# An attention and ternary feed-forward block on eight cores: value products taken one place later, and the start of the last stage laid out anew

### Which function is being tuned?

```python
def layernorm(x):
    return (x - mean(x)) / sqrt(var(x) + 1e-5)

def attention(x):
    q = x @ Wq.T + bq
    k = x @ Wk.T + bk
    v = x @ Wv.T + bv
    return softmax(q @ k.T / 32) @ v

def bitlinear(x, W, b):
    w_scale = clip(mean(abs(W)), 1e-5)
    Wq = clip(round(W / w_scale), -1, 1) * w_scale
    x_scale = clip(max(abs(x), axis=-1), 1e-5)
    xq = clip(round(x * 127 / x_scale), -128, 127) * x_scale / 127
    return xq @ Wq.T + b

x = x + layernorm(attention(layernorm(x)))
x = x + layernorm(bitlinear(gelu(bitlinear(x, W1, b1)), W2, b2))
```

### What does the change do?

The fourth value batch of slot s - 2 now runs where the first batch of slot s - 1 ran, and the first three batches of slot s - 1 stand each one place later, so that the third stands behind the last B strip. VectorE's additions into `z` follow the same order. In slots of the second half of the key groups, three of four key transposes are issued behind the first probability transpose of the slot instead of ahead of it. The query sums for the second pass are made at the start of a slot, one slot later; the scaling of `z` between the passes is done by GpSimd, with the inverse still from VectorE. The Wv load is cut in eight and issued in slots 119 to 122, the b1 load in two; the projection of tile 0 is done in slot 126 and its normalisation in slot 127, and the order behind the last slot is changed. The buffers of the last stage lie in other places, and x is loaded straight into the buffer of the residual.

```diff
-        w2b = at("w2b", [P, 4, E], F8, offset=r_v + 9 * 4096)
-        wv_bf = at("wv_bf", [P, 8, E], BF16, offset=r_v)
-        b1b = at("b1b", [P, H], F32, offset=r_v + 4 * 4096)
-        zt = at("zt", [P, 2, 8, P], BF16, offset=r_x)
-        xr = at("xr", [P, 2, E], F32)
-        xqt = at("xqt", [P, 2, 8, P], F16)
+        w2b = at("w2b", [P, 4, E], F8, offset=r_k1 + 24576)
+        wv_bf = at("wv_bf", [P, 8, E], BF16, offset=r_x)
+        b1lo = at("b1lo", [P, 2048], F32, offset=r_v)
+        zt = at("zt", [P, 2, 8, P], BF16)
+        xqb = at("xqb", [P, 2, E], F16)
+        b1hi = at("b1hi", [P, 2048], F32)
...
+                def normal(p):
+
+                    eng.wait_ge(d_fs, p + 1)
+                    if p:
+                        eng.wait_ge(s_zn, 32 * p)
+                    eng.wait_ge(d_z, 4 * (60 + p) + 4)
+                    for a in range(2):
+                        eng.tensor_scalar(out=zn[:, a, :], in0=z[:, 2 * p + a, :],
+                                          scalar1=fs[:, a:a + 1], scalar2=None,
+                                          op0=ALU.mult).then_inc(g_zn, 1)
...
+                    if 119 <= s < 123:
+                        eng.wait_ge(d_wo, 32)
+                        for i in range(2 * (s - 119), 2 * (s - 119) + 2):
+                            eng.dma_start(out=wv_bf[:, i, :],
+                                          in_=wvt[i * P:(i + 1) * P, :]).then_inc(s_wv, 16)
+                    if s == 125:
                         eng.wait_ge(p_pv, 4 * 124)
-                        eng.dma_start(out=wv_bf[:], in_=wvt.rearrange(
-                            "(c p) m -> p c m", p=P)).then_inc(s_wv, 16)
+                        eng.dma_start(out=b1lo[:], in_=b1_in[0:2048].partition_broadcast(
+                            P)).then_inc(s_b[0], 16)
...
+                def first_projection(half):
+
+                    hs_ = slice(half * 512, half * 512 + 512)
+                    eng.matmul(bank[7][:], ones_b[:], bv2[:, hs_], start=True, stop=False)
+                    for e in range(8):
+                        mm = eng.matmul(bank[7][:], zt[:, 0, e, :], wv_bf[:, e, hs_],
+                                        start=False, stop=(e == 7))
+                    mm.then_inc(p_j0, 1)
...
                     strip(D, p, 4, lambda i: tt[:, 0, i, :], True).then_inc(p_m5, 1)
-                    if s:
-                        values(s - 1, 0)
+                    if s >= 2:
+                        values(s - 2, 3)
                     eng.wait_ge(a_t1, s + 1)
                     strip(A, p, 1, lambda i: kk[:, 4 + i, lo], False).then_inc(p_m2, 1)
                     if p == 0:
                     eng.wait_ge(a_t4, s + 1)
                     strip(D, p, 6, lambda i: kk[:, 4 + i, hi], False).then_inc(p_m3, 1)
                     if s:
-                        values(s - 1, 1)
+                        values(s - 1, 0)
                     eng.wait_ge(a_t2, s + 1)
                     if p == 0:
                         eng.wait_ge(g_t, 16 * g + 15)
                     strip(B, p, 2, lambda i: kk[:, i, hi], False).then_inc(p_m7, 1)
                     if s:
-                        values(s - 1, 2)
+                        values(s - 1, 1)
+                    if s == 126:
+                        eng.wait_ge(d_wsc, 1)
+                        eng.wait_ge(s_wv, 128)
+                        eng.wait_ge(s_zt[0], 16)
+                        first_projection(0)
                     eng.wait_ge(d_c22, s + 1)
                     if p == 0:
                         eng.wait_ge(g_t, 16 * g + 16)
                     strip(B, p, 3, lambda i: tt[:, 2, i, :], False).then_inc(p_m4, 1)
                     if s:
-                        values(s - 1, 3)
+                        values(s - 1, 2)
+                    if s == 126:
+                        eng.wait_ge(a_j0, 1)
+                        first_projection(1)
...
                 eng.wait_ge(a_exp, 4 * (NS - 1) + 1)
-                eng.wait_ge(d_wsc, 1)
-                eng.wait_ge(s_wv, 16)
-                project(0)
+                values(NS - 2, 3)
+                project(1)
                 values(NS - 1, 0)
                 values(NS - 1, 1)
                 values(NS - 1, 2)
-                project(1)
                 values(NS - 1, 3)
...
-                def final(p, h):
+                def inverse(p, h):
...
+                    eng.reciprocal(out=fs[:], in_=fs[:]).then_inc(d_fs, 1)
+
+                def normal(p):
+
+                    eng.wait_ge(d_fs, 5 + p)
+                    eng.wait_ge(s_zn, 32 * (4 + p))
+                    eng.wait_ge(d_z, 4 * (124 + p) + 4)
...
+                def first_norm(k):
+
+                    eng.wait_ge(g_rv, 1)
+                    eng.tensor_scalar(out=xn2[:], in0=xn2[:], scalar1=mv3[:, 0:1],
+                                      scalar2=rv[:, k, 1:2], op0=ALU.subtract,
+                                      op1=ALU.mult).then_inc(dve, c.up())
+                    eng.wait_ge(dve, c.n)
+                    eng.wait_ge(s_xr[0], 16)
+                    eng.tensor_tensor(out=x2(0), in0=xn2[:], in1=x2(0),
+                                      op=ALU.add).then_inc(d_x2, 1)
+
                 for s in range(NS):
                     if s >= 2:
-                        zadd(s - 2, 3)
+                        zadd(s - 2, 2)
                     kap = s + 6
                     norm = 8 <= kap < NKX
                     weights = QNT0 <= s < QNT0 + 32
+                    if 63 <= s < 67:
+                        eng.wait_ge(s_q2ld, 16 * (s - 62))
+                        qsums(s - 63)
...
                     if s >= 1:
-                        zadd(s - 1, 1)
+                        zadd(s - 1, 0)
                     eng.wait_ge(p_m7, s + 1)
                     eng.wait_ge(a_t4, s + 1)
                     if s:
...
+                    if s == 127:
+                        eng.wait_ge(a_j0, 2)
+                        k = moments(lambda half: xn2[:, half * 512:half * 512 + 512])
...
+                    if s == 127:
+                        first_norm(k)
                     if s >= 1:
-                        zadd(s - 1, 2)
-                    if 62 <= s < 66:
-                        final(s - 62, 0)
-                    if s >= 126:
-                        final(s - 126, 1)
+                        zadd(s - 1, 1)
...
+                    if 62 <= s < 66:
+                        inverse(s - 62, 0)
+                    if s >= 126:
+                        inverse(s - 126, 1)
+                        normal(s - 126)
...
+                zadd(NS - 2, 2)
                 zadd(NS - 2, 3)
-                after_project(0)
+                summed(0)
+                exponents(3, 1)
+                inverse(2, 1)
+                normal(2)
+                scaled(0)
                 zadd(NS - 1, 0)
                 zadd(NS - 1, 1)
-                final(2, 1)
-                exponents(3, 1)
+                rounded(0)
+                projected(1)
                 zadd(NS - 1, 2)
-                after_project(1)
                 zadd(NS - 1, 3)
-                final(3, 1)
...
+                def first_copy(half):
+
+                    eng.wait_ge(p_j0, half + 1)
+                    if half == 0:
+                        eng.wait_ge(s_wo[0], 256)
+                        eng.wait_ge(s_wo[1], 256)
+                    eng.copy(out=xn2[:, half * 512:half * 512 + 512],
+                             in_=bank[7][:]).then_inc(a_j0, 1)
...
-                    if 8 <= kap < NK and (kap >= NKX or kap % 4 == 0):
+                    if 8 <= kap < NK and kap % 4 == 0:
                         g = kap // 4
...
+                    if s == 125:
+                        eng.wait_ge(p_pv, 4 * 124)
+                        eng.wait_ge(s_zn, 16 * 8)
+                        load_z(0)
+                        load_z(1)
...
-                    if 63 <= s < 67:
-                        store_zn(s - 63, 0)
+                    if 64 <= s < 68:
+                        store_zn(s - 64, 0)
                     if s == 127:
                         store_zn(0, 1)
-                    if s == 126:
-                        load_row(0)
-                        load_row(1)
...
-                    if 8 <= kap < NKX and kap % 4:
+                    if 8 <= kap < NK and kap % 4:
+                        if kap >= NKX:
+                            eng.wait_ge(s_v[kap % 2], 32 * ((kap - NKX) // 2 + 1))
                         turn(kap)
                 turn_p(NS - 1, 1)
+                def turn_x(t):
+                    eng.wait_ge(d_xq, t + 1)
+                    if t >= 2:
+                        eng.wait_ge(p_h, 8 * (t - 1))
+                    eng.dma_start_transpose(xqt[:, t % 2], xq(t)).then_inc(s_xqt, 16)
+
                 store_zn(1, 1)
...
+                load_x2(2)
+                load_x2(3)
+                store_zn(2, 1)
+                turn_x(0)
+                load_z(2)
```

(83 more changed lines are left out.)

120 lines of the change are left out of this document (58 added, 62 removed).

### What does the profiler show before the change?

The page is one execution under the profiler, slowest core; times in us unless marked ns, Lnnn a source line. Parts: engine busy times, 40 slices in busy tenths (PEclk is TensorE's granted clock), DMA queues, the critical chain, the costliest instruction groups (busy, mean ns, idle before and its releaser), DMA issues.

```text
span 2563.0 us, 39119 instructions; the slowest of 8 cores (2521.5 to 2563.0 us)
## 1 busy us (share of the span) xinstructions
PE 2338.6 (91%) x10468; PEld 1024.9 (40%) x10468; DVE 1697.0 (66%) x3531; ACT 1156.2 (45%) x2202; POOL 707.4 (28%) x711
## 2 busy tenths in 40 slices
PE   5899999999999998789999998998998789999997
PEld 2344444444444443333444443443443334444443
DVE  7356777777777765544557886886744667777775
ACT  4445555555555554444554433333333344444442
POOL 1333434333333342333333343343320000000000
PEclk8899999999999999899999999998889899999999
DMA  8538798888878879788888989988646733333322
GB/s 277 150 91 198 181 195 193 188 194 189 191 187 186 200 154 206 197 187 194 194 189 191 213 196 180 209 200 189 154 106 145 201 74 83 79 79 83 83 58 66
DMA packets 731815, 418.39 MB, mean 163 GB/s; under 512 B 651728, under 2 KB 651728, under 8 KB 727120
## 3 DMA queue, kind: packets, MB, share of 16 engines
q1 hardware_dynamic: 714048, 333.56, 60.4%
q0 software_dynamic: 15104, 71.84, 9.4%
q10 hardware_dynamic: 2448, 10.49, 1.0%
HBM read 201.86 MB, written 56.62 MB: 101 GB/s over the span
## 4 chain that ended last, share of the span: by engine, by line
PE 49%; DVE 15%; DMA 14%; issue 9%; ACT 7%; SPq 4%; POOL 2%; DVEq 1%; ACTq 0%; POOLq 0%
PE bank L545 21%; PE bank L530 19%; DMA pt<-pbuf 11%; PE bank L617 3%; PE bank L628 3%; SPq L1395 2%; PE bank L522 2%; ACT pbuf L1223 2%; DVE s L988 2%; DVE hh L1073 2%; ACT hq L1366 2%; DMA kb<-vr 1%; DVE z L803 1%; DVE cm L975 1%; DVE mh L819 1%
## 5 line engine op out<-in xcount | busy, mean ns | idle before, releaser
L545 PE MATMUL bank<-vr,pt 128*128 128x512 f16 x4096 | 996.4, 387 | 95.5 <-DMA pt<-pbuf 86.8
L545 PEld LDWEIGHTS bank<-vr,pt 128*128 128x128 f16 x4096 | 401.8, 99 | 615.8 <-issue 193.9
L803 DVE SCALAR_TENSOR_TENSOR z<-z,al,bank 128x512 f32<-128x512 f32 x480 | 357.5, 745 | 324.4 <-PE bank L545 317.3
L530 PE MATMUL bank<-kb,qs 128*128 128x512 f16 x2048 | 540.1, 387 | 22.4 <-ACT bank L1268 19.6
L1223 ACT ACTIVATE pbuf<-bank,nb,kcol 128x512 f16<-128x512 f32 x256 | 199.1, 778 | 760.7 <-DVE nb L824 760.7
L391 POOL TENSOR_TENSOR tb<-kb 128x512 f16<-128x512 f16 x128 | 148.6, 1161 | 1068.5 <-DMA kb<-vr 1049.9
L530 PE MATMUL bank<-tb,qs 128*128 128x512 f16 x1536 | 405.6, 388 | 20.9 <-DVE cm L939 17.5
L530 PEld LDWEIGHTS bank<-kb,qs 128*128 128x128 f16 x2048 | 202.2, 99 | 278.1 <-issue 64.0
L617 PE MATMUL bank<-w1a,xqt 128*128 128x512 fp8e4 x896 | 217.7, 383 | 33.5 <-DMA xqt<-pt 17.6
L530 PEld LDWEIGHTS bank<-tb,qs 128*128 128x128 f16 x1536 | 150.6, 100 | 220.4 <-issue 68.6
L1223 ACT ACTIVATE pbuf<-sc,nb,kcol 128x512 f16<-128x512 f32 x256 | 205.3, 802 | 0.0
(11 more groups left out here) (138 smaller groups left out, 2380.9 us busy)
## 6 DMA issues: line engine op xcount, KB each, us to landing
xb<-x_in SPq DMA_DIRECT2D x124, 512.0 KB, 5.4
xn_scr<-vr SPq DMA_DIRECT2D x128, 256.0 KB, 6.1
vr<-xn_scr SPq DMA_DIRECT2D x128, 256.0 KB, 3.5
wstream<-w1t POOLq DMA_DIRECT2D x32, 1024.0 KB, 6.3
wstream<-w2t POOLq DMA_DIRECT2D x32, 1024.0 KB, 6.4
w_scr<-wo SPq DMA_DIRECT2D x32, 256.0 KB, 3.9
xr<-x_in SPq DMA_DIRECT2D x16, 512.0 KB, 4.4
y_out<-osb ACTq DMA_DIRECT2D x16, 512.0 KB, 2.6
```

The lines of the kernel that those rows point to most:

```text
L530: mm = eng.matmul(out[:], qs[:, p, slot, i, :], src(i), start=(first and i == 0), stop=(i == 3), skip_group_check=True)
L545: mm = eng.matmul(ZB[b][:], pt[:, a, s % 2, kt, :], vt(kap, kt // 4)[:, half * 512:half * 512 + 512], start=(kt == 0), stop=(kt == 7))
L803: eng.scalar_tensor_tensor(out=dst, in0=dst, scalar=al[:, a, s % 2:s % 2 + 1], in1=ZB[b][:], op0=ALU.mult, op1=ALU.add).then_inc(d_z, 1)
```

### How fast was the old version?

| | before |
|---|---|
| time, median of 3 runs | 2549.45 us (2547.14 to 2648.45) |
| the profiled execution | 2564.58 us, span of its slowest core 2563.0 us |
| spans of the 8 cores | 2521.5 to 2563.0 us |
| busy share PE, DVE, ACT, POOL | 91%, 66%, 45%, 28% |
| idle of PE before L545 (value products) | 95.5 us, of it 86.8 us until DMA pt<-pbuf |
| idle of PE before L530 (strips), kb / tb form | 22.4 us / 20.9 us |
| HBM traffic | 101 GB/s over the span |

### What was expected?

TensorE was taken as the bound in the 128 slots; 2549.5 - 57 (transpose waits) - 12 (clock) - 12 (last stage) - 5 (middle slots) + 5 (new waits), about 2468 us, 8 times in 10 between 2420 and 2525 us.

### Faster or slower?

The edit saved 3.0% of the run time.

The changed kernel took 2489.27 us (median of five, lowest 2455.37) against 2547.14 us (median of five, lowest 2540.14) for the kernel before. The ratio of their undisturbed runs is 0.970, 95% interval 0.965 to 0.975; 2549.5 us times 0.970 is 2473 us.

The account below looks back on a forecast made before the run.

Parts of the forecast that it names:

- the main reason: In the 128 slots: TensorE's short waits for transposed probabilities mostly vanish with more work ahead of each waiting batch.
- the slack counted ahead of the first batch: Ahead of every batch that waits for a transpose: one batch and one B or D strip more, 1.7 + 0.9 us.
- Waits for the transposes: Whole run: of about 86 us of TensorE's waits for transposed probabilities, 55 to 60 us go; 57 in the sum.
- New waits: In slots 126 and 127 and for VectorE's second maximum: about 5 us added.
- Clock: TensorE's granted clock, 0.95 later in the slots: fewer gaps return some of it, about 12 us.
- Query sums and scaling moved out of the middle slots: Middle slots: taking query sums and final scaling out of them saves about 5 us more.
- The last stage: The 17.6 us wait for xqt shrinks by some 12 us, with first projection and normalisation under the last slots.
- The other side: DMA engines pass 0.9 in shorter slots, landings lengthen, waits return at the new places: 2555 us; slower given 0.03.
- only as a danger: In the second half's slots: key transposes standing in the queue ahead of its transpose would lengthen landings; no separate size.
- one loop: In each slot: the third value batch waits for its transpose, 1.43 us late, and the next B strip stands behind it.

### Why was the prediction right, and where it was not?

The forecast was 2468 us from 2549.5, a ratio of 0.968; the measured ratio is 0.970. The direction, the size and the main reason held. Three steps did not hold as they were put: the slack counted ahead of the first batch, the size of the new waits, and what the moves out of the middle slots give. That the sum came so close is in part luck, as told at the end of this part.

**The main cause.** The time fell because the value batches, which need the DMA transposes of the probabilities, run one place later in the slot, and the fourth one two slots on. In the kernel before TensorE waited 72.8 us on a core (median) for those transposes, about half ahead of the first batch and half ahead of the third. With the new places alone, on the kernel before, that wait was 6.9 us and the time 2501.27 us, a ratio of 0.976; with the places alone put back in the changed kernel it was 76.6 us and the time 2542.72 us, ratio 0.995. The transposes themselves became hardly faster: in slots 86 to 119 of core 2 the median time from issue to landing was 4.5 us before and 4.3 after.

**Waits for the transposes, 55 to 60 of 86 us forecast to go.** On the slowest cores they went from 86.8 to 15.8 us, over the cores from 72.8 to 12.0, so some 60 to 70 us. For the third batch the slack was counted rightly: one batch and one strip, 2.6 us, against waits of about 2 us. For the first batch it was not. The prediction gave it the same 2.6 us, but a batch and three strips, 4.3 us, now run ahead of it. So its waits went almost to nothing, from 29 to 45 us on a core to 0 to 5, and 7 to 16 us are left ahead of the third.

**New waits, forecast at 5 us.** This term was mis-sized. The wait for VectorE's second maximum (of bank B, ahead of B's last strip) alone went from 23 to 43 us on a core (39 waits on the slowest against 22). Two things make it. With the new places alone it went to 44 us, nearly all of the rise in slots 86 to 119, where VectorE also quantises weights: while TensorE waited for a transpose, VectorE caught up in its shadow, and with that wait gone its own lateness shows. In the changed kernel 7 of the 20 us are there, and 13 are in the middle, where VectorE waits for GpSimd, told below; a single such wait of TensorE is 9.7 us long.

**Clock, 12 us forecast.** The median of the cores' granted clocks went from 0.976 to 0.983, and the three groups of matmuls of the slots were busy 1911 us before and 1901 after (medians over the cores), 11 us. The size is right, though the 0.95 from which the prediction argued is that of the slowest core; six of the others stood at 0.98 to 1.00 in the same stretch.

**Query sums and scaling moved out of the middle slots, 5 us forecast.** The middle, slots 61 to 69, became 8 us shorter (137.3 to 128.9). The moves without the new places of the batches gave 10 us (127.6), and the new places without the moves gave 8 (129.3), so the two do not add up, and on top of the new places the moves gave nothing. The reason is GpSimd's scaling: it takes 2.8 us an instruction against VectorE's 0.75 for the same work in the kernel before, and VectorE stood still 7.72 and 11.60 us for it, which made TensorE wait 4.99 and 9.73 us. With the scaling back on VectorE the middle took 118.6 us, 10 us less.

**The last stage, 12 us forecast.** From slot 127 to the end it went from 564.5 to 553.1 us, 11 us, and the wait for xqt, the transposed input of the first feed-forward product, from 17.6 to 6.1 and 1.5. In the kernel with only the new places this stage stayed at 566.0, and with only the places put back it stayed at 552.5, so the gain belongs to its new layout. The last slots before it, 119 to 127, fell by 11 us; the new places alone give 7 there, and the rest of the change without them 8.

**The other side: DMA engines past 0.9 would bring the waits back.** The share did pass 0.9, to 0.92 to 0.96 in slots 86 to 119, and seven of the 8 cores had no wait for a transpose there; the eighth, at 0.96, had 5.8 us. In slots 69 to 86, at 0.89 to 0.94, 9 us of waits were left (median). With the key transposes put back to their old place, the share in those slots was higher, 0.98 to 1.00 on six cores, and the waits were fewer, 0 to 2.5 us; on one core TensorE was busy 220.88 of 221.00 us at 1.00. A high share means little here as long as each landing comes within its slack.

**Key transposes behind the first probability transpose.** The prediction had this only as a danger. In the whole it is neutral: with it undone the ratio is the same 0.970. Inside it is not: slots 69 to 86 took 237.2 us with it and 223.6 without, and slots 86 to 119 took 439.6 with it and 459.3 without. Part of the first difference is two cores of the changed kernel at a granted clock of 0.92 to 0.93; with the same order and the scaling on VectorE these slots took 231.4 us. The loss goes with waits for the transposes, 9 us against 2 (medians). In the gain, 13 of the 20 us are waits for the second maximum (10 us with the order, 23 without), and 6 are matmul time; why VectorE is later is not explained. It was argued to come from the store of the quantised weights, which stood behind the key transposes; with the store put first the slots still took 458.2 us. VectorE's quantising does take longer without this order, 145 us against 138, as more of it runs beside GpSimd, but the length of the slots does not follow that time from run to run.

**Why a batch must stand behind B's last strip.** The prediction argued from one loop, in which a late third batch delays the last B strip. There is a second chain that it did not see. With the third batch left ahead of that strip, and all others at the new places, the kernel took 2590.78 us, 1.6% more than before: the second strip of the next slot into bank A then waited for ScalarE's copy of A into B, 143 us on a core, since only 3.6 us of TensorE's work lay over a chain of maximum, exponentials and copy that took 4.3 us or more. So the rotation by one place works as it leaves a batch in every gap; with one batch left out of the rotation it does not.

**How the sum came out.** Over the cores (medians) the span fell from 2535 to 2454 us, 81 us. Waits for the transposes gave 61 us, matmul time 16 in the whole program (2308 to 2292) and the last stage's waits 11; the second maximum took 20 back. The other 13 us are smaller waits, for ScalarE, for GpSimd's key sums and for VectorE's additions into `z`, none of them a term of the prediction. So the 15 us by which the new waits were put too low, and the 5 us of the moves, were made good by two terms that came out some 4 us better each and by waits that it had not counted.

### What carries over to other kernels?

When a wait is a little longer than one piece of independent work, move the consumer back by one such piece; the transfer need not become faster. Before counting the gain, list every chain that crosses the loop, with the work that covers each, since removing one wait shows the next engine's lateness: with the new places alone, 21 us of it for 66 us of waits removed. An engine that frees another from a short task must be able to do it faster than the first one needs its result, or the buffer between them, again.

### What did the runs show of the hardware?

A full DMA share did not go with waits. In the changed kernel with the key transposes put back, six cores had a mean DMA share of 0.98 to 1.00 for some 220 us (slots 69 to 86), and TensorE waited 0 to 2.5 us for transposes in them; in the changed kernel, at 0.89 to 0.94 in the same slots, it was 1.8 to 11.3 us.

VectorE's instructions can be stretched while GpSimd works. Of the quantising instructions of core 2 in slots 86 to 119, those with no GpSimd instruction beside them took 0.75 us (one input tensor) and 1.29 us (two) at most, those beside one up to 1.65 and 2.09 us in the changed kernel. Small ones show it too. In the changed kernel, core 5, the same 128x32 multiply ran alone and then beside one of GpSimd's key sums (start, length, what):

```profile
1032.03 0.19 DVE L899 TENSOR_TENSOR fl<-fl,fx 128x32 f32<-128x32 f32 x1
...
1056.95 1.15 POOL L405 TENSOR_TENSOR tb<-kb,tb 128x512 f16<-128x512 f16 x1
1056.98 1.18 DVE L899 TENSOR_TENSOR fl<-fl,fx 128x32 f32<-128x32 f32 x1
```

It took 0.19 us, and 1.18 us the second time, when it ended at 1058.16, just after GpSimd's sum at 1058.10. The Trainium skill, in "SBUF — State Buffer", section "SBUF: two separate sides", says that VectorE, when it reads two SBUF inputs, and a GpSimd instruction that reads SBUF take a shared pair of ports as an exclusive lock for the whole instruction, and the other one waits. The trace agrees for this pair, with 1.18 us against 0.19.
